# The transposed quantised rows of a transformer layer: one VectorE copy in place of two ScalarE copies

## What was changed

The unit `xqT` leaves ScalarE's program. VectorE's program takes it at the same place C, in one copy:

```diff
 # ScalarE
-                if found is None or found[0] not in ("xT", "q", "k", "maxT", "xqT"):
+                if found is None or found[0] not in ("xT", "q", "k", "maxT"):
...
-                elif name == "xqT":
-
-                    nc.scalar.copy(xqT[:, 0, :], shared[:, :].bitcast(BF16)[:, 0:T])
-
-            def rest_of_xqT(s, r):
-                found = unit_at(s, r, C)
-                if found is not None and found[0] == "xqT":
-                    nc.scalar.copy(xqT[:, 1, :], shared[:, :].bitcast(BF16)[:, T:2 * T]).then_inc(shared_free, 1)
...
                 exp(s, r, 3)
-                rest_of_xqT(s, r)
                 unit(s, r, E)
 # VectorE
-                if found is None or found[0] not in ("v", "maxT", "wo", "ffn"):
+                if found is None or found[0] not in ("v", "maxT", "wo", "xqT", "ffn"):
...
+                elif name == "xqT":
+                    nc.vector.tensor_copy(xqT[:, :, :].rearrange("p k t -> p (k t)"),
+                                          shared[:, :].bitcast(BF16)).then_inc(shared_free, 1)
```

## What the kernel has to compute

```python
def layer(x, wq, bq, wk, bk, wv, bv, wo, bo, rhs):
    n = layernorm(x)                                      # no gain, no bias
    q, k, v = split_heads(n @ wq + bq), split_heads(n @ wk + bk), split_heads(n @ wv + bv)
    q, k = rope(q), rope(k)
    attn = softmax(einsum("bhqd,bhkd->bhqk", q, k) * 16 ** -0.5)
    x = x + merge_heads(einsum("bhqk,bhkd->bhqd", attn, v)) @ wo + bo
    f = layernorm(x)
    f_scale = max(abs(f), over a token's 256 numbers) / 127
    r_scale = max(abs(rhs), over a column) / 127
    f_q, rhs_q = round(f / f_scale), round(rhs / r_scale)  # whole numbers from -127 to 127
    return x + (f_q @ rhs_q) * f_scale * r_scale
```

## Baseline

| | before |
|---|---|
| time, median of 3 runs | 1180.92 us |
| the profiled execution's own time | 1181.99 us |
| its span in the profile | 1180.2 us |
| TensorE (PE) busy | 1063.8 us, 90% |
| VectorE (DVE) busy | 835.7 us, 71% |
| ScalarE (ACT) busy | 763.9 us, 65% |
| GpSimd (POOL) busy | 632.7 us, 54% |
| granted TensorE clock, mean | 0.971 of full speed |
| chain that ended last, by engine | PE 76%, DVE 9%, issue 7%, ACT 4% |

### Profiler output for the unedited kernel

How to read it: one execution, slowest core, us unless ns; L and a number is a source line. 1 busy time by engine, 2 the same in 40 slices (tenths; PEclk the granted TensorE clock), 3 DMA queues, 4 the chain that set the end, 5 groups by cost and what they waited for, 6 DMA issues and landing times.

```text
span 1180.2 us, 19518 instructions
## 1 busy us (share of the span) xinstructions
PE 1063.8 (90%) x5578; PEld 448.8 (38%) x5578; DVE 835.7 (71%) x1143; ACT 763.9 (65%) x1474; POOL 632.7 (54%) x681
## 2 busy tenths in 40 slices
PE   3488999999999999999999999999999999999732
PEld 2243434444444444344344444344344444423121
DVE  2457677877768778687868778687878787788332
ACT  1217787767667777667767777667777777777600
POOL 2836262647556575557556575557576576521233
PEclk9998999999999999999999999999999999999965
DMA  3203133332414343242414333232424342320120
GB/s 109 93 32 108 28 90 86 90 109 59 107 47 126 73 118 81 75 109 56 111 49 126 73 113 86 68 104 63 113 57 123 74 126 57 105 78 20 56 64 18
DMA packets 95364, 96.78 MB, mean 82 GB/s; under 512 B 15554, under 2 KB 90946, under 8 KB 95298
## 3 DMA queue, kind: packets, MB, share of 16 engines
q1 hardware_dynamic: 93346, 94.47, 28.9%
q10 hardware_dynamic: 1952, 1.58, 0.5%
HBM read 27.27 MB, written 8.91 MB: 31 GB/s over the span
## 4 chain that ended last, share of the span: by engine, by line
PE 76%; DVE 9%; issue 7%; ACT 4%; POOL 2%; DMA 2%; POOLq 0%; DVEq 0%; ACTq 0%; SPq 0%
PE y_acc L902 19%; PE scoresT L869 17%; PE scores L884 15%; PE shared L855 13%; PE shared L846 10%; DVE rowmax L702 3%; ACT probs L572 3%; DVE f_amax L767 2%; PE shared L829 1%; DVE f L684 1%; PE shared L839 1%; DVE y_recip L755 1%; DMA xn<-in_L_attn_x_dram 1%; PE shared L833 1%; DMA yT<-recips 1%
## 5 line engine op out<-in xcount | busy, mean ns | idle before, releaser
L702 DVE TENSOR_REDUCE rowmax<-scores 128x2 f32<-128x1024 f32 x512 | 620.2, 1220 | 161.8 <-PE scores L884 159.1
L572 ACT ACTIVATE probs<-scoresT 128x512 f32<-128x512 f32 x1024 | 597.4, 601 | 182.8 <-PE scoresT L869 160.1
L869 PE MATMUL scoresT<-q_stack,k_stack 98*128 98x512 bf16 x1024 | 389.5, 385 | 27.2 <-ACT probs L572 23.9
L884 PE MATMUL scores<-k_stack,q_stack 96*128 96x512 bf16 x1024 | 309.1, 383 | 2.9 <-DVE rowmax L702 2.7
L902 PE MATMUL y_acc<-probs,v_ones 128*17 128x512 f32 x2048 | 271.9, 603 | 1.7 <-ACT y_quad L601 1.7
L869 PEld LDWEIGHTS scoresT<-q_stack,k_stack 98*128 98x128 bf16 x1024 | 98.0, 97 | 250.1 <-ACT probs L572 183.9
L884 PEld LDWEIGHTS scores<-k_stack,q_stack 96*128 96x128 bf16 x1024 | 100.8, 99 | 99.3 <-DVE rowmax L702 7.7
L548 ACT ACTIVATE qk<-shared,bqk 128x256 f32<-128x256 f32 x128 | 61.1, 477 | 76.7 <-PE shared L846 76.7
L505 POOL TENSOR_TENSOR parts<-qk,sin_sb 128x512 f32<-128x512 f32 x32 | 41.0, 1281 | 119.0 <-ACT qk L548 119.0
L502 POOL TENSOR_TENSOR parts<-qk,cos_sb 128x512 f32<-128x512 f32 x32 | 46.6, 1458 | 94.8 <-ACT qk L548 94.8
L464 POOL TENSOR_TENSOR parts<-qk,parts 128x1024 bf16<-128x1024 f32 x32 | 68.3, 2137 | 53.5 <-ACT parts L586 53.5
(11 more groups left out here) (80 smaller groups left out, 898.4 us busy)
## 6 DMA issues: line engine op xcount, KB each, us to landing
q_stack<-parts SPq DMA_DIRECT2D x192, 128.0 KB
k_stack<-parts SPq DMA_DIRECT2D x192, 128.0 KB
xn<-in_L_attn_x_dram SPq DMA_DIRECT2D x17, 512.0 KB, 7.7
y_raw<-y_quad SPq DMA_DIRECT2D x128, 64.0 KB
yT<-recips SPq DMA_DIRECT2D x32, 256.0 KB
x<-in_L_attn_x_dram SPq DMA_DIRECT2D x15, 512.0 KB, 3.8
out_dram<-f SPq DMA_DIRECT2D x15, 512.0 KB, 4.7
q_stack<-maxparts SPq DMA_DIRECT2D x128, 4.0 KB, 1.7
```

The lines of the kernel that those rows point to most:

```text
L572: nc.scalar.activation(probs[:, h % 8, kt, :], scoresT[kt % 2][:, :], ACT.Exp, scale=SCALE).then_inc(exp_done, 1)
L702: nc.vector.tensor_reduce(rowmax[:, g % 2, col:col + 2], scores[pair][:, :, :], AX.X, ALU.max).then_inc(rowmax_done, 1)
L869: nc.tensor.matmul(scoresT[kt % 2][:, :], k_stack[:, parity(b), h, kt * P:(kt + 1) * P], q_stack[:, parity(b), h, :], start=True, stop=Tru ...
L884: last = nc.tensor.matmul(scores[pair][:, u, :], q_stack[0:ROWS, parity(b), h, qt * P:(qt + 1) * P], k_stack[0:ROWS, parity(b), h, :], sta ...
```

## A guess before measuring

TensorE was taken as the pace, with its few idle moments deciding. About 0.23 us a batch over 15 to 16 batches gave 3.5 us gained, so 1177.4 us, range 1174.4 to 1181.2 us.

## On the chip

Run time stayed within half a per cent, down by 0.25%.

The changed kernel takes 1178.95 us (median of 20 runs, 1175.12 to 1180.63); the kernel before, run beside it, takes 1181.51 us (median of 20 runs, 1179.34 to 1184.93). The ratio is 0.9975, with a 95% interval of 0.9966 to 0.9983: a gain of 2 to 4 us, about 2.6 us by the medians. The profiled span goes from 1180.2 to 1178.4 us.

A forecast was written before the change was run, and what follows sets the result against it.

The forecast's parts named there:

- the sum: Whole kernel: about 0.23 us gained a batch, over 15 to 16 batches, makes 3.5 us.
- The place of the gain: TensorE's score matmul waits 0.31 us for an exponential behind ScalarE's first copy; without that copy, it gains about 0.25 us.
- Its size in a batch: Each batch: the ffn result and next ffn matmuls start some 0.22 us earlier, about 0.23 us gained a batch.
- The price on VectorE: VectorE's added copy of 1024 numbers takes 1.23 us, or 0.7 us if packed, and just fits its idle time.
- the other side that the prediction named: VectorE's 1.45 us idle time overrun, ffn result 0.3 us later each batch, end near 1185.5 us; slower by over 0.2%: 0.10.
- The last batch has no other work around the copy: Last batch: 1.23 us against two partly overlapping copies changes the end by a few tenths at most.

## Afterwards

### Why the prediction was right in the batches and wrong at the end

The change makes the kernel 2.6 us faster by the medians (1181.51 to 1178.95 us, a ratio of 0.9975, with an interval of 0.9966 to 0.9983). The main cause is that one exponential of each batch no longer stands behind a ScalarE copy of the transposed quantised rows (`xqT`): the score matmul that needs this exponential starts 0.27 us earlier, and each batch is 0.27 us shorter. With a copy of 464 numbers put back on ScalarE ahead of that exponential the batch went back from 64.30 to 64.56 us (64.58 us in the kernel before) and the kernel to 1182.21 us; with the same copy behind the exponential the batch stayed at 64.30 us and the kernel took 1177.99 us. The forecast was 1177.4 us with a range of 1174.4 to 1181.2 us, which holds the measured 1178.95 us; but one of its steps was wrong. That the total came so near is in part luck: the sum lacks a loss of 1.67 us near the end, and the steady batches and the end give back a little more than it put down.

- **The place of the gain: right.** The prediction took the 0.31 us in which TensorE waited for the exponential as the one moment to win. After the change that wait is not there, and TensorE's waits for exponentials fell from 23.9 us in 38 times to 19.3 us in 26.
- **Its size in a batch: nearly right.** It put down 0.23 us a batch: the exponential would start 0.46 us after its matmul, and VectorE, with a copy of 1.23 us to make, would come free just when the result of the ffn matmuls is wanted. Measured were 0.42 us and 0.27 us; VectorE sat idle 0.68 us ahead of the ffn result, so it waited for TensorE and did not hold it back.
- **The price on VectorE: sized too high, without harm.** It reckoned with a copy of 1.23 us, or 0.7 us if packed bf16 goes faster, and it took 0.67 us. The Trainium skill, page "VectorE: DVE Perf Modes", section "Why PSUM operands drop a tier", says that a PSUM operand still allows the packed two-results mode for 16-bit data and none for float32; this trace agrees, with 0.67 us for 1024 bf16 numbers and 0.69 us for 512 float32 numbers from the same bank. That the added work fits into VectorE's idle time was right for the longer copy too: with a maximum of 0.67 us ahead of the copy, 1.26 us together, the batch stayed at 64.30 us and the kernel took 1177.83 us. So the other side that the prediction named, VectorE's idle time overrun and an end near 1185.5 us, did not come about even then.
- **The last batches: wrong.** "The last batch has no other work around the copy" looked at the last copy alone, and there it holds: from the last transposes to the end the kernel goes from 11.94 to 11.57 us. The step that failed is the one ahead of it, from the last batch but one to the last, which the sum counted as one of 15 to 16 equal gains of 0.23 us. Every engine runs a fixed sequence of slots, and in the kernel's last stretch the slots of the last two batches are moved closer together. So the copy of the last batch but one shares a slot with the second of the two reciprocals of the last batch's softmax sums, and stands ahead of it in VectorE's program. The copy waits 4.41 us for its transposes, the reciprocal waits with it, and the transfers that it starts set when the scaled attention output is ready for TensorE: the stretch between the last two batches' transposes grew from 31.04 to 32.71 us. With the reciprocals put ahead of the copy the stretch took 31.54 us and the kernel 1176.25 us. On ScalarE the same waiting copy had held up nothing: behind the two copies (at 1138.27 and 1138.76 us) ScalarE had no work until 1169.31 us.

The account of the two profiled executions: 1.49 us lost before the first `xqT`, 4.59 us won from batch 1 to 15 (14 steps of about 0.27 us make 3.8 us, the rest is scatter at the turns of the loop), 1.67 us lost in the last step, 0.37 us won at the end; together 1.80 us, the difference of the spans. The 1.49 us are no effect of the change that any run showed: in four other runs, of the changed kernel with small edits, that first stretch took 250.63 to 252.02 us, against 250.94 us before. Without the start and the turns of the loop, 3.8 us and 0.37 us won and 1.67 us lost make 2.5 us, about the 2.6 us between the medians.

### What to carry to other kernels

When work moves from one engine to another, look at what stands behind it in the new engine's program, in every stage where the program's order differs, the last batches above all: the copy that waited 4.41 us held up the reciprocal behind it, and work that waited harmlessly on an idle engine may block a chain on a busy one. What a moved copy gives back is not its duration but the wait that it caused: look for the instruction behind it whose reader is standing still, and ask whether moving the copy behind that instruction would do as well. For a change worth a quarter of a per cent, the step between the same two points of successive batches tells more than the times: over the runs that leave the exponential's place alone, the same step of the steady batches repeated to 0.02 us in all but one case, where the times scatter by 5 us.

### What the runs showed that was not expected

A tiny VectorE instruction can take as long as the GpSimd instruction beside it. At the start of the changed kernel (timeline):

```profile
40.94 1.26 POOL L508 TENSOR_TENSOR qk<-parts 128x512 f32<-128x512 f32 x1
40.95 1.27 DVE L631 TENSOR_SCALAR probs<-probs 128x2 f32<-128x2 f32 x1
```

Two numbers in each partition took 1.27 us and ended with GpSimd's instruction. In four other runs, of the changed kernel with small edits, the same instruction took 1.27 or 1.28 us. In the kernel before it took 0.17 us:

```profile
42.79 1.29 POOL L508 TENSOR_TENSOR qk<-parts 128x512 f32<-128x512 f32 x1
42.80 0.17 DVE L640 TENSOR_SCALAR probs<-probs 128x2 f32<-128x2 f32 x1
```

Here too the two start 0.01 us apart, so the recorded start alone does not tell who waits. In the changed kernel's execution the first transposes of x began 1.84 us earlier (13.55 us, against 15.39 us), and by the second transposes of the quantised weights, behind this instruction and another that took 2.14 us where it had taken 1.28 us, it was 0.19 us late (52.17 us, against 51.98 us). The Trainium skill, page "SBUF — State Buffer", section "SBUF: two separate sides", says that VectorE in its two-port modes and GpSimd share a port pair that one of them holds for its whole instruction, whichever starts first. The 1.27 us agree with that; the 0.17 us, also recorded 0.01 us behind the start of GpSimd's instruction, do not, and no run shows what decides between the two.

In the looped part every second step is some 4 us longer (68.8 us, against 64.6 us, in the kernel before). At the turn of the loop ScalarE stands still 2.45 us with no releaser, and TensorE waits for it (timeline of the kernel before):

```profile
344.35 0.60 ACT L572 ACTIVATE probs<-scoresT 128x512 f32<-128x512 f32 x1 [2.45 <-issue]
...
345.00 0.39 PE L869 MATMUL scoresT<-q_stack,k_stack 98*128 98x512 bf16 x1 [2.75 <-ACT probs L572]
```

These steps scatter from 66.7 to 69.8 us over the six traces, far more than the 0.27 us of the change. What the turn waits for was not tried.
